# Second super's x issued earlier in head and queue, and the unread TensorE passes cut to the first 16

## The diff under test

The constants of the schedule move by a few slots. The unread passes after the first 16 go. In SyncE's queue the writes of the second super's sorted x go ahead of `load_xt0(1)`, its loads ahead of `write_plain(1)`, and the third super's moves ahead of the tower's weights; `write_plain` comes behind `write_x` in every super. ScalarE sorts the second super before chunk 0, the dense work goes from chunk 3 to chunk 7, and chunk 0 runs `layer1` at later slots. The diff is whole but for its places in the file.

```diff
...
 H1, H2 = 512, 256
 
 
-WARM_UP = (16, 10, 8)
-FILL = 2
+WARM_UP = (16, 0, 0)
+FILL = 0
 
 EARLY = 256
 LATE = B - EARLY
...
 
 X_AT = 0
 Z1_AT = (1, 4, 10, 13)
-Z1_HI_AT = (3, 7, 11, 17)
-Z1_LO_AT = (3, 7, 11, 17)
-
-
-X16_AT = 20
-Z16_AT = (15, 22)
-ROUND_AT = (19, 27)
-Z16_LO_AT = (18, 28)
-L1_AT = (7, 13, 15, 22, 23)
+Z1_HI_AT = (3, 6, 10, 17)
+Z1_LO_AT = (3, 7, 11, 18)
+
+
+X16_AT = 18
+Z16_AT = (15, 20)
+ROUND_AT = (19, 24)
+Z16_LO_AT = (18, 26)
+L1_AT = (7, 13, 17, 22, 23)
+L1_FIRST_AT = (15, 17, 19, 21, 25)
 U_HI_AT = 23
 U_AT = 26
 U_LO_AT = 24
-S1_AT = {(0, 30): 0, (1, 14): 1}
+S1_AT = {(0, 28): 0, (1, 15): 1}
 
 
 SORT_AT = 5
...
                     .then_inc(r0_rest, 16)
             sp.wait_ge(z16_ready, 1)
             load_x16(sp, 0, x016_loaded[1])
-            load_xt0(1)
 
             def move(S):
-                write_plain(S)
                 sp.wait_ge(sorted_ready, S)
                 for e in range(2):
                     write_x(S, e, x_sorted[:, S % 2, e, :], x_written)
+                write_plain(S)
                 load_x(S)
                 load_xt(S)
 
-            move(1)
-            for dst, src in ((wt1[:, :, :], w_top1.rearrange("(k p) n -> p k n", p=128)),
-                             (wt2[:, :, :], w_top2.rearrange("(k p) n -> p k n", p=128)),
-                             (wt3[:, :], w_top3), (bt1[:, :], b_top1), (bt2[:, :], b_top2)):
-                sp.dma_start(dst, src).then_inc(tower_in, 16)
-            sp.dma_start(dense[:, :], dense_t).then_inc(dense_in, 16)
-            sp.dma_start(wt1_dense[:, :], w_top1_dense).then_inc(dense_in, 16)
-
-            sp.wait_ge(ind_set, 2)
+            sp.wait_ge(sorted_ready, 1)
+            for e in range(2):
+                write_x(1, e, x_sorted[:, 1, e, :], x_written)
+            load_xt0(1)
+            load_x(1)
+            write_plain(1)
+            load_xt(1)
+            move(2)
             sp.dma_start(ind_dram, ind[:, :, :].rearrange("p w s -> p (w s)")).then_inc(ind_written, 16)
             sp.wait_ge(ind_written, 16)
             row = 3 * SB
...
             sp.wait_ge(ind_written, 16 * 10)
             sp.dma_start(ind[:, :, :].rearrange("p w s -> p (w s)"), ind_dram).then_inc(ind_loaded, 16)
 
-            for S in range(2, SUPERS):
+            for dst, src in ((wt1[:, :, :], w_top1.rearrange("(k p) n -> p k n", p=128)),
+                             (wt2[:, :, :], w_top2.rearrange("(k p) n -> p k n", p=128)),
+                             (wt3[:, :], w_top3), (bt1[:, :], b_top1), (bt2[:, :], b_top2)):
+                sp.dma_start(dst, src).then_inc(tower_in, 16)
+            sp.dma_start(dense[:, :], dense_t).then_inc(dense_in, 16)
+            sp.dma_start(wt1_dense[:, :], w_top1_dense).then_inc(dense_in, 16)
+
+            sp.wait_ge(ind_set, 2)
+            for S in range(3, SUPERS):
                 move(S)
 
             sp.wait_ge(y_ready, 2)
...
             load_x0(act, (2, 3))
             copy_x(0)
             round_z16(0)
+            sort_x(1)
             round_u(0)
 
             for c in range(CHUNKS):
...
                             relu_u(m)
                     if e == 1 and n == (S2_AT if m < CHUNKS else S2_LAST_AT) and S > 0:
                         copy_s2(S - 1)
-                    if e == 0 and n == SORT_AT and S + 1 < SUPERS:
+                    if e == 0 and n == SORT_AT and 0 < S < SUPERS - 1:
                         sort_x(S + 1)
                     if c > 0 and n == POS_AT:
                         positive(c - 1)
-                    if c == 3 and n == 4:
+                    if c == 7 and n == 4:
 
                         act.wait_ge(dense_in, 32)
                         act.activation(dense_parts[:, :], dense[:, :], ACT.Copy).then_inc(dense_hi_ready, 1)
-                    if c == 3 and n == 7:
+                    if c == 7 and n == 7:
                         act.activation(wt1_dense_parts[:, :], wt1_dense[:, :], ACT.Copy).then_inc(dense_hi_ready, 1)
                         act.wait_ge(tower_in, 16 * 5)
 
...
                             low_u(m)
                     if (e, n) in S1_AT:
                         sum_u(S, S1_AT[(e, n)])
-                    if c == 3 and n == 11:
+                    if c == 7 and n == 11:
                         dve.wait_ge(dense_hi_ready, 2)
                         dve.tensor_tensor(dense_parts[64:128, :], dense[64:128, :], dense_parts[64:128, :].bitcast(F32),
                                           ALU.subtract).then_inc(dense_lo_ready, 1)
...
                     if kind == "T":
                         tail_part(parts_now)
                         parts_now += 1
-                    if m < CHUNKS and n in L1_AT:
-                        layer1(m, L1_AT.index(n))
+                    steps = L1_AT if c else L1_FIRST_AT
+                    if m < CHUNKS and n in steps:
+                        layer1(m, steps.index(n))
                     if e == 1 and n == (CLOSE_AT if m < CHUNKS else CLOSE_LAST_AT) and S > 0:
                         if S == 1:
                             pe.wait_ge(ind_loaded, 16)
```

## The program it belongs to

```python
for W in filters:                                  # two filters
    z = jnp.einsum('bhd,bmd->bhmd', x0, prev)      # products of all pairs of rows, per d
    cur = jax.nn.relu(jnp.einsum('bpd,pn->bnd', z.reshape(b, h*m, d), W[0]))   # 128 maps
    prev = cur
    outs.append(cur)
z = jnp.sum(jnp.concatenate(outs, axis=1), axis=-1)   # (512, 256)
h = jnp.concatenate([z, dense_ctx], axis=1)           # (512, 272)
h = jnp.maximum(h @ W_top1 + b_top1, 0.0)             # 512
h = jnp.maximum(h @ W_top2 + b_top2, 0.0)             # 256
y = h @ W_top3                                        # (512, 1)
```

## Baseline

| what | value |
|---|---|
| median of 3 runs | 881.49 us |
| profiled execution, its own time | 881.37 us |
| its span | 879.6 us |
| TensorE matmuls busy (PE) | 844.8 us, 96% |
| VectorE busy (DVE) | 801.4 us, 91% |
| ScalarE busy (ACT) | 724.1 us, 82% |
| GpSimd busy (POOL) | 750.5 us, 85% |
| granted TensorE clock, 60 to 70 us and 70 to 80 us | 0.73 and 0.93 of full speed |
| VectorE's wait for the second super's R, one time | 5.8 us |
| TensorE busy, 250 to 350 us | 99.42 of 100 us |
| VectorE busy, 250 to 350 us | 96.55 of 100 us |

### One profiled run, no edit

The page is one execution under the profiler, slowest core; times in us unless marked ns, Lnnn a source line. Parts: engine busy times, 40 slices in busy tenths (PEclk is TensorE's granted clock), DMA queues, the critical chain, the costliest instruction groups (busy, mean ns, idle before and its releaser), DMA issues.

```text
span 879.6 us, 15084 instructions
## 1 busy us (share of the span) xinstructions
PE 844.8 (96%) x3640; PEld 677.9 (77%) x3640; DVE 801.4 (91%) x2552; ACT 724.1 (82%) x2379; POOL 750.5 (85%) x692
## 2 busy tenths in 40 slices
PE   4879989999999999999999999999999999999998
PEld 3467868788787878878787887878788787878875
DVE  4369999999999999999999999999999999999965
ACT  3567978989898898988888898988898888888861
POOL 6577988989999898989999898999989899877861
PEclk9998999999999999999999999999999999999999
DMA  7782530706234170804417080531707053250000
GB/s 220 117 156 75 125 47 24 147 9 153 13 100 72 35 137 10 159 7 108 63 42 129 10 161 5 123 48 48 124 15 156 4 136 35 66 102 1 0 2 1
DMA packets 104827, 65.59 MB, mean 75 GB/s; under 512 B 79521, under 2 KB 90401, under 8 KB 100770
## 3 DMA queue, kind: packets, MB, share of 16 engines
q1 hardware_dynamic: 98530, 58.85, 34.1%
q0 software_dynamic: 4096, 2.11, 1.6%
q10 hardware_dynamic: 2112, 3.67, 1.2%
HBM read 59.43 MB, written 5.16 MB: 73 GB/s over the span
## 4 chain that ended last, share of the span: by engine, by line
PE 66%; DMA 9%; DVE 9%; SPq 7%; ACT 4%; issue 4%; POOL 0%; DVEq 0%; ACTq 0%
PE P L926 18%; PE P L929 18%; PE P L932 18%; DMA R<-x_dram 7%; DVE acc L803 5%; PE acc L919 3%; PE acc L920 3%; ACT t L608 3%; PE acc L921 3%; SPq L333 2%; SPq L361 1%; DMA x_dram<-x_sorted 1%; DVE z_lo L736 1%; SPq L348 1%; DVE zb L729 1%
## 5 line engine op out<-in xcount | busy, mean ns | idle before, releaser
L608 ACT ACTIVATE t<-P,xT 128x128 f32<-128x128 f32 x2048 | 585.3, 388 | 64.9 <-PE P L932 53.8
L453 POOL TENSOR_TENSOR t<-t 128x512 f32<-128x512 f32 x384 | 498.4, 1298 | 77.9 <-ACT t L608 65.5
L803 DVE SCALAR_TENSOR_TENSOR acc<-P,xT,acc 128x128 f32<-128x128 f32 x1664 | 467.4, 341 | 22.0 <-PE P L932 18.8
L926 PE MATMUL P<-w_hi,u_hi 128*128 128x512 f32 x1024 | 406.7, 397 | 4.0 <-DVE sums L813 3.2
L929 PE MATMUL P<-w_lo,u_hi 128*128 128x512 f32 x1024 | 400.8, 391 | 0.0
L932 PE MATMUL P<-w_hi,u_lo 128*128 128x512 f32 x1024 | 400.4, 391 | 0.0
L926 PEld LDWEIGHTS P<-w_hi,u_hi 128*128 128x128 f32 x1024 | 192.6, 188 | 54.0 <-ACT t L608 4.5
L932 PEld LDWEIGHTS P<-w_hi,u_lo 128*128 128x128 f32 x1024 | 192.7, 188 | 42.8 <-DVE u_lo L762 0.4
L929 PEld LDWEIGHTS P<-w_lo,u_hi 128*128 128x128 f32 x1024 | 192.8, 188 | 39.7 <-issue 1.0
L444 POOL DMA_INDIRECT gathered<-tables,rows x128 | 122.9, 960 | 21.3 <-issue 7.6
L574 ACT ACTIVATE z_hi<-zb 128x512 fp32r<-128x512 f32 x120 | 75.9, 632 | 37.4 <-DVE zb L729 37.4
(11 more groups left out here) (107 smaller groups left out, 379.6 us busy)
## 6 DMA issues: line engine op xcount, KB each, us to landing
R<-x_dram SPq DMA_DIRECT2D x60, 512.0 KB, 8.5
X<-x_dram SPq DMA_DIRECT2D x136, 64.0 KB, 2.2
X<-x_dram SPq DMA_DIRECT2D x60, 128.0 KB, 2.7
w_raw<-w ACTq DMA_DIRECT2D x8, 256.0 KB, 5.7
gathered<-tables,rows POOLq DMA_INDIRECT x128, 2.5
x_plain<-gathered SPq DMA_DIRECT2D x15, 128.0 KB, 1.7
x_dram<-x_sorted SPq DMA_DIRECT2D x30, 64.0 KB, 1.8
xT<-x_plain SPq DMA_DIRECT2D x15, 128.0 KB, 12.9
```

What stands on the lines that cost most here:

```text
L453: pool.tensor_tensor(total, total, t[:, s, k, :], ALU.add).then_inc(pool_step, 1)
L608: op = act.activation(t[:, b % 2, i, N * j:N * j + N], P[:, a % A_BANKS, N * j:N * j + N], ACT.Copy, scale=x_of(S, e, q, 4 * i + j))
L803: dve.scalar_tensor_tensor(product if step == CHAIN - 2 else at, product, x_of(S, e, q, 4 * HALF + step), before, ALU.mult, ALU.add).then_ ...
L926: pe.matmul(dst, hi, w1_hi[:, columns], start=True, stop=False)
```

## Expected

The prediction took TensorE to bound the kernel, busy 99.42 of 100 us from 250 to 350 us. From 881.5 us it took 5.8 us for the head and 1 us for the steady slots: 874.7 us, range 870 to 880.5.

## Timing with the edit

Run time went down by 0.59%.

The changed kernel takes 875.33 us, the median of 20 runs (872.31 to 880.92), beside 881.71 us for the kernel before on the same chip (20 runs, 877.33 to 883.89). The ratio is 0.9941, with a 95% interval of 0.9927 to 0.9954: 5.2 us less, worked out as 881.71 x 0.0059. (The ratio goes by all runs and not by the two medians, which lie 6.4 us apart; the interval belongs to the ratio.)

The account below looks back on a forecast made before the run.

Parts of the forecast that it names:

- R comes 3.6 us earlier; with the half clock gone, 5.8 us: Ahead of chunk 2: second super's R 3.6 us earlier, plus 2.2 us from passes no longer at half clock.
- Chunk 0's waits lie ahead of the gap that R ends, so they decide little: Chunk 0: low-clock loss of 2.4 us against a 2.58 us wait and 2.8 us of fill passes removed; little effect.
- the estimated 2.4 us: Start of chunk 0: loss if TensorE, without the unread passes, begins at low clock, on eight passes that take 3.67 us.
- The dense work (three subtractions on VectorE for the tower) costs the same in chunk 7: Dense work moved to chunk 7: same cost as before, so no term in the sum.
- The steady slots gain 1 us: Shifted steady slots: priced at a gain of 1 us.
- The way to the other side: Each super's queue, `write_plain` between write and loads: 0.6 us in 14 supers, 8.4 us, 884.1 us; chance of slower 0.10.

Follow-up runs that it names:

- the second profile: The changed kernel run and profiled again, unchanged, on another chip beside the kernel before: 874.78 us, 0.9949 of before (0.9932 to 0.9966).

## Review

### Why the prediction held, and which of its steps did not

The main cause of the 5.2 us is the x move: the second super is sorted ahead of chunk 0, and its writes and loads go ahead in SyncE's queue. Its R (the rows that VectorE multiplies by for the first layer) reaches VectorE 6.62 us earlier (57.55 us, not 64.17 us), so that TensorE no longer stands 5.47 us ahead of chunk 2's first layer and no longer runs at half clock behind that. With this one part undone in the changed kernel, the time was 1.0015 of before instead of 0.9941. The part alone isn't enough, though: put alone on the kernel before, it gave 0.9995 and 0.9975; with the moved slots (the later first layer in chunk 0, and the "steady slots", the shifted places of the steps in the other chunks), 0.9950, which is the whole gain (each with an interval of about 0.0017 to either side). Which of the slots matter is open: the x move with chunk 0's later first layer gave 0.9959, with the steady slots 0.9953. "Ahead" and "lead" below are read from the trace: the start of the same block sum on VectorE before the change less that after it.

The forecast of 874.7 us lies beside 875.33 us, and part of that is luck. In the profiled pair the head brought 8.45 us where the sum had 5.8 us; the dense work and the end took back 2.71 us (7.50 - 4.79) and 1.70 us, for which it had nothing.

- *R comes 3.6 us earlier; with the half clock gone, 5.8 us.* The mechanism was right, the size too small: R came 6.62 us earlier, and the kernel was 8.45 us ahead at the end of chunk 1. I had let the stall in the queue behind the small-element xT load hold the loads back to a start near 40 us. They started at 39.06 us, after 2.5 us in which the queue waited for the writes to land, and the first eight then took 3.66 us to issue (3.58 us before), so in this profile no stall of their own was left; in the second profile they took 4.34 us, and with the x move alone 5.28 and 4.32 us. I had also taken the way from the loads' start to R as fixed, 20.6 us; it was 18.5 us. From the issue of R's own loads it was 12.9 us instead of 15.1 us. In the kernel before, the tower's weights were issued right behind them, at 51.63 us. With the x move undone but the weights still issued later, R's loads were issued at 49.05 us, as before, and R was there at 61.58 us, 2.59 us earlier. So the way was longer where the weights followed; that they caused it is likely but not shown, as no run moved them alone. That TensorE's gap would close was right, and in this profile no stand is marked there, where I had 2 or 3 us.
- *Chunk 0's waits lie ahead of the gap that R ends, so they decide little.* This step failed, by the traces. They decided little only while R was late. With R on time and the slots of before, TensorE stood in chunk 0 for the first super's own R (1.86 and 3.09 us in two profiles), and the lead at the end of chunk 1 was 7.70 and 5.09 us; with the first layer of chunk 0 at later slots it was 8.31 us. The times bear it out only for the moved slots together (0.9950 beside 0.9995 and 0.9975). For the unread passes nothing speaks against the step: the eight passes of the first layer ahead of chunk 0 take 5.16 to 6.24 us in the four profiles without the unread passes and 3.67 us in the kernel before, 1.5 to 2.6 us more, around the estimated 2.4 us; and with all of them put back the lead at the end of chunk 1 was 8.47 us, and the kernel took 0.9959 of before (0.9921 to 0.9996), not told from the changed kernel.
- *The dense work (three subtractions on VectorE for the tower) costs the same in chunk 7.* For the place this held as far as the runs tell; what the sum left out is that the moved steady slots make this work dearer wherever it stands. Against the kernel before, its going from chunk 3 won 4.79 us and its coming to chunk 7 cost 7.50 us. In chunk 7 TensorE stood 3.71 us instead of 3.01 us and then ran at half clock for some 5 us, which it had not done at the dense work in the profile of before. But with the moved steady slots and the dense work still in chunk 3 the stand was 3.69 and 3.72 us, with the old slots 3.01 to 3.04 us; and the x move with all slots and the dense work in chunk 3 took 0.9950 of before, no different from the changed kernel. With the three subtractions spread over chunks 7, 9 and 11 the kernel took 0.9892 of before, so the cluster costs the changed kernel 4 to 5 us.
- *The steady slots gain 1 us.* Not settled: from the end of chunk 7 to the last sum the lead grew by 1.58 us in one profile of the changed kernel and fell by 0.06 us in the other.
- *The way to the other side, 0.6 us later in each of 14 supers because the plain write stands between write and loads.* It did not come: 8.4 us of lead would have been lost from chunk 7 to chunk 31, but from there to the last sum it changed by +1.58 and -0.06 us in the two profiles of the changed kernel.
- The end was left out of the sum. From the last block sum it took 11.7 us instead of 10.0 us in the changed kernel, with a granted clock of 0.82 between 860 and 868 us (1.00 at the same place before). The rows give this to the execution rather than to the change: the same stand of 1.72 us lies there in all eleven profiles; four of them, the kernel before among them, end in 10.0 us at full clock and seven in 11.5 to 11.7 us with slow passes behind the stand, and the kernel with the x move alone did both. Why the clock falls there in some executions was not tried.

The half clock is the common price of the long stands, and the rows show it as 0.43 us from pass to pass where 0.23 us is usual. The Trainium skill, in "TensorE: Matmul & The Clock Gate", Part 1, has an idle array fall to 1.2 GHz and gives 426.7 ns from start to start for matmuls of 512 columns there; the traces agree. The page also calls the number of slow matmuls variable from run to run, and here the stands at the dense work were followed by 6 to 13 slow passes.

### What to carry to other kernels

A stand that a late load ends hides smaller stands ahead of it; when the load is moved forward, ask which of them comes out, and move that in the same change. A short job off the path (here three subtractions, 4 us of VectorE's time in 875) is not free to place: put in one lump into a full engine it made TensorE stand 3.0 to 3.7 us, and the half clock behind the stand cost another 1.2 to 2.6 us where it came (6 to 13 passes, 0.2 us each); cut into three pieces, two chunks apart, it cost 0.5 us of lead instead of 7.5 us. And a right total is no proof of its terms: follow the lead between two traces from block to block.

### What the runs showed that had not been expected

The two subtractions of the dense weights take 3.33 us in a row, but 0.68 us each when spread. What GpSimd does meanwhile differs. GpSimd in the kernel after, 219 to 224 us, where VectorE's two subtractions ran from 220.65 to 223.98 us:

```profile
219.25 0.96 POOL L451 DMA_INDIRECT gathered<-tables,rows  x1
220.22 3.20 POOL L460 TENSOR_TENSOR t<-t 128x512 f32<-128x512 f32 x2
```

VectorE and then GpSimd in the kernel with the dense work spread, near 270 us:

```profile
269.91 0.68 DVE L889 TENSOR_TENSOR wt_dense_parts<-wt_dense,wt_dense_parts 32x512 fp32r<-32x512 f32 x1
```

```profile
269.75 0.96 POOL L451 DMA_INDIRECT gathered<-tables,rows  x1 [0.15 <-issue]
270.73 2.67 POOL L460 TENSOR_TENSOR t<-t 128x512 f32<-128x512 f32 x2
```

A subtraction that starts while GpSimd only issues a gather takes 0.68 or 0.69 us, the first of the lump among them. One that starts while GpSimd adds takes about 1.67 us (3.33 for two), and GpSimd's two additions take 3.20 us instead of 2.67 us. The Trainium skill says in "SBUF — State Buffer", Who interferes with whom, that a VectorE instruction with both inputs in SBUF contends with a GpSimd instruction that reads SBUF, and that the later one of the two blocks; the traces agree, 1.67 us beside 0.68 us. So about 2 us of the 4 us lump are this wait, worked out as 3.33 - 2 x 0.68; no run took it away by itself.

The stands of TensorE do not tell by their length alone whether half clock follows. After 3.01 us at the dense work in chunk 3 the kernel before went on at full clock; after 3.01, 3.02 and 3.04 us at the same place three executions with the x move (two of it alone, one with chunk 0's slots) ran at half clock for 6 to 8 passes.
